# When queued expert blocks, result indices and result fetches are let into the turns of a hand-planned graph and mixture-of-experts kernel

## The chip, the cores and the metric

The kernel runs on one core of one Trainium2 chip. The metric is device time in microseconds; the kernel before takes 2568.56 us, the median of three runs (2566.20 to 2574.96).

## The reference, cut to what matters

Two layers are computed for 12,500 nodes of 256 features. The first gathers a row for each of 212,500 edges, weighs it, sums the rows by destination, multiplies by a 256x256 matrix and adds the result to `x`. The second sends each node to two of eight experts.

```python
msgs = features[edge_src] * edge_weight[:, None]
agg = jax.ops.segment_sum(msgs, edge_dst, num_segments=N_NODES, indices_are_sorted=True)
x = x + einsum('ni,oi->no', agg, W) + b            # features = layernorm(x)

logits = xf @ gate_w + gate_b                      # xf = layernorm(x)
top2_vals, top2_idx = top_k(softmax(logits), 2)
# for each of 8 experts, with its weight we (0 where it was not chosen):
h = gelu(xf @ w1 + bb1)                            # 256 -> 512
acc = acc + we[:, None] * (h @ w2 + bb2)           # 512 -> 256
x = x + acc
```

## The kernel before, in words

**Edges.** The edges come in 208 groups of 1024. For group g GpSimd issues eight indirect DMAs (L523, `gather`) that fetch 8x128 rows into one of three buffers; TensorE multiplies them with a one-hot, weighted `spread` matrix (L885, `sums`), 16 matmuls a group. GpSimd may gather group g only when TensorE has summed group g-3.

**Nodes.** When the edges of a 128-node tile are summed, the tile goes through the 256x256 matrix (`linear`), layer norm and the router (`gate`, `softmax`, `choose`, `place`). Tiles are routed in 17 parts of 8 to 2 tiles (`PARTS`), and the parts form three epochs (`EPOCH_SIZES`). `place(k)` works out where each node of part k goes in its two experts' queues, and `list_items(k)` lists the blocks of 128 queue slots that are then full.

**Sorting.** After that each tile of the part is sorted by expert on TensorE, one tile a turn (`sort`), stored to a staging area in HBM by ScalarE's queue (L1129), and copied from there, one DMA for each expert's run, into the experts' queues `slots` by the queue of the sync engine SP (L504, `copy_some_runs`; from tile 92 on half of them by GpSimd). SP waits for the tile's staging store and for the landing of the runs of the tile before. After an epoch's last tile SP waits for its runs and writes eight blank tails (L671, `fill_tails`).

**Items.** An item is one block of 128 slots of one expert; there are 217, of which epochs 0, 1 and 2 hold 0-114, 115-181 and 182-216. SP loads the block and the expert's first weights (L688 and L691, `load_xi`); before the first item of a part it waits until every run of the part (and at an epoch's end every tail) has landed. TensorE transposes the block (L949, `turn_xi`), makes the hidden layer (L962, `up`), ScalarE applies Gelu, and TensorE makes the output (L978, `down`); VectorE adds the bias and weighs it (`result`). ScalarE stores results of the first two epochs to `yq`; those of the last are scattered by GpSimd (L551).

**Fetching results.** For the 84 tiles of the first two epochs VectorE works out which row of `yq` holds each of a node's two results (L1604 to L1608, `index_results`), GpSimd fetches them with two indirect DMAs a tile (L564, `gather_results`), VectorE adds them (L1612, L1614) and SP stores the output.

**The plan.** Nothing of this order is found at run time. `plan` fills a list of turns, and every engine goes through its own part of each turn in order. Turn tau gathers group tau, sums group tau-1 and adds group tau-2; it is `busy` while tau < 208. 225 turns are planned. A step `(a, b, c, entering)` is one move of the item pipeline: SP loads item `entering`, TensorE transposes item c, multiplies item b up and item a down. So an item that enters in one step is transposed in the next. A busy turn has one step, and two in an even turn while more than 6 listed items wait. In a busy turn TensorE does the first step before the group's `sums` and the second after them. SP's order in a busy turn is: output stores, `load_xi`, node rows for fetched tiles, the next `x` tile, and last the copies of the tile that was sorted (`send`). A part is open for its items a number of turns after `sent_at`, the turn in which its last tile's copies are issued; that number is `ITEM_LAG`, and it is 1, or 3 at an epoch's end.

The parts of epoch 0 are sent in turns 26, 45, 62, 79, 96, 113 and 130, and their first items (0, 4, 20, 36, 52, 68 and 84) enter in turns 28, 47, 64, 81, 98, 115 and 134. VectorE indexes one tile a turn in turns 126 to 179 and 190 to 207 and the last twelve in 208 to 210; GpSimd fetches one tile a turn in turns 160 to 207 (48 tiles) and the other 36 in batches from turn 210 to 219.

Of the kernel before, what the change touches and what calls it, by code (L numbers as in the profile page):

```python
# [23 lines left out]
NG = -(-E_EDGES // GROUP)  # L24
# [22 lines left out]
PART_OF = [k for k, n in enumerate(SIZES) for _ in range(n)]  # L47
NK = len(PARTS)
NE = len(EPOCH_SIZES)
EPOCH_OF = [m for m, e in enumerate(EPOCH_SIZES) for _ in e]  # L50
# [4 lines left out]
BATCH, BATCHES, LATE_BATCH = 4, 3, 4  # L55
# [6 lines left out]
FIRST_ITEM = [sum(EPOCH_ITEMS[:m]) for m in range(NE + 1)]  # L62
# [4 lines left out]
STAGES = 3  # L67

SHARED = (range(0, 4), range(4, 8))

ITEM_LAG = (1, 3)
XI = 6
XB = 3
W1B = 4
# [17 lines left out]
def ends_epoch(k):  # L92
    return k == NK - 1 or EPOCH_OF[k + 1] != EPOCH_OF[k]
# [6 lines left out]
def sure_items(k):  # L100

    m = EPOCH_OF[k]
    if ends_epoch(k):
        return FIRST_ITEM[m + 1]
    return FIRST_ITEM[m] + max(0, (2 * (PARTS[k][1] - EPOCH_TILES[m]) * P - NX * (P - 1)) // P)
# [54 lines left out]
def plan(with_sums):  # L160
# [3 lines left out]
    part_done, sent_at = {}, {}  # L164
    soft_at, choose_at, place_at = {}, {}, {}
    send_next, item_next, fetch_next, result_at = 0, 0, 0, {}
    stored, batch, first_batched, keep_next = 0, 0, -1, LATE
    listed_at, index_at, index_next = {}, {}, 0
    lin_at, gate_at, refill_at = {}, {}, {}
    while True:  # L170
# [5 lines left out]
        busy = t.busy = with_sums and tau < NG  # L176
# [16 lines left out]
        if gate < NT and gate in lin_at and lin_at[gate] < tau:  # L193
            k = PART_OF[gate]
# [39 lines left out]
        if turns and turns[-1].sort >= 0:  # L234
            t.stage = turns[-1].sort
            if t.stage == PARTS[PART_OF[t.stage]][1] - 1:
                sent_at[PART_OF[t.stage]] = tau
        open_to = max([sure_items(k) for k in sent_at if sent_at[k] + (ITEM_LAG[ends_epoch(k)] if busy else 0) < tau], default=0)
        waiting = open_to - item_next
        n_steps = (1 + (waiting > 6 and tau % 2 == 0)) if busy else 2 if NK - 1 not in sent_at else 3  # L240
        for _ in range(n_steps):
# [24 lines left out]
        if t.listing >= 0:  # L266
            listed_at[t.listing] = tau
        while index_next < LATE and len(t.index) < (1 if busy else BATCH):
            last_part = max(k for k in range(NK) if EPOCH_OF[k] == EPOCH_OF[PART_OF[index_next]])
            if not listed_at.get(last_part, tau) + 4 < tau:  # L270
                break
            index_at[index_next] = tau
            t.index.append(index_next)
            index_next += 1
        all_sent = sent_at.get(NK - 1, tau) < tau
        most = 1 if busy else BATCH if tau >= NG + 2 or not with_sums else 0
        while fetch_next < LATE and len(t.fetches) < most:
            last_result = result_at.get(FIRST_ITEM[EPOCH_OF[PART_OF[fetch_next]] + 1] - 1, tau)
            if not max(index_at.get(fetch_next, tau), last_result + (1 if busy else 0)) < tau - (1 if busy else 0):
                break  # L280
            if not busy and first_batched < 0:
                if stored < fetch_next:
                    break
                first_batched = fetch_next
            t.fetches.append(fetch_next)
            fetch_next += 1
# [11 lines left out]


(PLAN, FIRST_BATCHED), (PLAN_GENERAL, GENERAL_BATCHED) = plan(True), plan(False)  # L300
FIRST_SHARED = min(u for t in PLAN if not t.busy for u in ([t.stage] if t.stage >= 0 else []) + t.quick)

# [15 lines left out]
def build(nc, x, src, dst, wgt_in, first, last, gnn_wT_in, gnn_b, gate_w, gate_b, w1_in, b1_in, w2_in, b2, out):  # L318
# [13 lines left out]
    with ExitStack() as s:  # L332
# [139 lines left out]
        def batch_loads(plan, n):  # L472

            return sum(len(t.fetches) for t in plan if 0 <= t.batch <= n and t.batch % BATCHES == n % BATCHES)
# [38 lines left out]
        def _(pool):  # L513
# [52 lines left out]
            def gather_batch(plan, t, fast, first_batched):  # L566
                q = t.batch % BATCHES
                if t.batch == 0:
                    if fast:
                        pool.wait_ge(summed, NG)  # L570
                    if first_batched:
                        pool.wait_ge(res_ready, first_batched)
                if t.batch >= BATCHES:
                    pool.wait_ge(batch_out[q], 16 * batch_loads(plan, t.batch - BATCHES))
                for u in t.fetches:
                    gather_results(u, pairs[(u - first_batched) % TB], batch_got[q])
# [1233 lines left out]
```

## Time and profile before

| | |
|---|---|
| median of three runs | 2568.56 us |
| the profiled execution | 2568.56 us, its span 2566.9 us |
| mean granted TensorE clock | 0.91 |
| last matmul of the 208 groups ends | 2308.4 us |
| last scatter of a result is issued | 2541.5 us |

The span runs from the first to the last instruction; 1.7 us of the profiled execution's time lie around it. Times in the rows count from the span's start. PE is TensorE, PEld its weight loads, DVE is VectorE, ACT ScalarE, POOL GpSimd, and SPq a DMA issued by SP. In the timeline a line is a run of like instructions: start, how long the run took, engine, line, operation, count, and in brackets the idle time before it and what ended it.

### The profile page before, as it was taken

How to read it: one execution, taken by the hardware profiler on the slowest of the kernel's cores; microseconds unless marked ns; L12 is line 12 of the kernel's file. 1: busy time of each engine (PE TensorE's matmuls, PEld its weight loads, DVE VectorE, ACT ScalarE, POOL GpSimd, SP SyncE). 2: the span in 40 equal slices, each digit the busy share in tenths (PEclk: the TensorE clock that was granted, in tenths of full speed). 3: DMA queues.
4: the chain of work that ended last, by engine and by line, in shares of the span. 5: the costliest groups of instructions: out<-in, count | busy, mean ns of one | idle time of the engine just before them, and what ended most of it. 6: DMA issues, size and time to landing. Idle time of an engine off the chain costs nothing.

```text
span 2566.9 us, 46927 instructions
## 1 busy us (share of the span) xinstructions
PE 2069.9 (81%) x11178; PEld 1625.8 (63%) x11179; DVE 1591.4 (62%) x6566; ACT 653.7 (25%) x1900; POOL 1802.5 (70%) x1909
## 2 busy tenths in 40 slices
PE   4666786688899889888897899896978878886595
PEld 2444564477677677765775678674757666765485
DVE  7888546446565465465666756776776656776344
ACT  3332111122222122221321223221223222232131
POOL 7665777777777777777767767577777777752473
PEclk8776888899999999998999999998989889998797
DMA  8766755867868879778788699597889788795696
GB/s 285 250 206 211 233 176 167 258 217 250 292 215 272 262 222 293 255 233 271 221 263 274 200 302 299 171 307 251 272 275 315 230 272 281 262 284 199 221 370 227
DMA packets 304350, 646.04 MB, mean 252 GB/s; under 512 B 62536, under 2 KB 197226, under 8 KB 291402
## 3 DMA queue, kind: packets, MB, share of 16 engines
q1 hardware_dynamic: 145320, 325.55, 37.4%
q0 software_dynamic: 90384, 248.17, 32.2%
q10 hardware_dynamic: 68370, 69.23, 7.7%
q8 instruction: 100, 1.64, 0.3%
q14 instruction: 176, 1.44, 0.2%
HBM read 543.70 MB, written 208.20 MB: 293 GB/s over the span
## 4 chain that ended last, share of the span: by engine, by line
POOL 26%; PE 19%; DVE 18%; issue 14%; DMA 11%; SPq 11%; ACT 1%; DVEq 1%; ACTq 0%; POOLq 0%
POOL rows L523 22%; SPq L504 8%; PE bank L885 7%; DMA slots<-stage 5%; PE bank L978 5%; PE bank L962 4%; DMA stage<-sorted_x 3%; POOL got L564 2%; DVE spread L1366 2%; DVE bn L1345 2%; SPq L454 1%; PE bank L905 1%; DVE pre_bn L1322 1%; DVE square_n L1413 1%; POOL rows L564 1%
## 5 line engine op out<-in xcount | busy, mean ns | idle before, releaser
L523 POOL DMA_INDIRECT rows<-xhat,src_t x1488 | 1423.0, 956 | 500.8 <-issue 446.2
L885 PE MATMUL bank<-rows,spread 128*80 128x256 f32 x3328 | 870.4, 421 | 163.4 <-DMA rows<-xhat,src_t 70.8
L885 PEld LDWEIGHTS bank<-rows,spread 128*80 128x80 f32 x3328 | 548.7, 168 | 445.7 <-issue 200.7
L978 PE MATMUL bank<-w,hT 128*128 x1736 | 439.1, 398 | 46.3 <-DVE y_sb L1593 29.0
L962 PEld LDWEIGHTS bank<-xiT,w 128*128 128x128 f32 x3472 | 423.9, 193 | 28.6 <-issue 8.2
L962 PE MATMUL bank<-xiT,w 128*128 128x128 f32 x3472 | 427.7, 277 | 9.8 <-ACT xiT L1150 5.6
L1166 ACT ACTIVATE hT<-bank,b1T 128x128 f32<-128x128 f32 x868 | 247.6, 368 | 672.7 <-PE bank L962 455.5
L978 PEld LDWEIGHTS bank<-w,hT 128*128 128x128 f32 x1736 | 326.8, 198 | 101.0 <-issue 61.7
L1379 DVE TENSOR_TENSOR acc<-acc,bank 128x160 f32 x208 | 66.9, 322 | 506.8 <-PE bank L875 455.7
L1366 DVE TENSOR_SCALAR spread<-iota_w,dst_rel,wgt 128x80 f32<-128x80 f32 x1488 | 366.2, 338 | 0.2
L523 POOL DMA_INDIRECT rows<-in_x,src_t x176 | 168.4, 957 | 75.9 <-issue 51.0
L1590 DVE TENSOR_TENSOR y_sb<-bank,b2B 128x256 f32<-128x256 f32 x217 | 91.5, 422 | 181.2 <-PE bank L978 171.6
L1110 ACT ACTIVATE sums_n<-bank 80x256 f32<-80x256 f32 x186 | 69.7, 375 | 385.8 <-PE bank L885 385.6
L913 PE MATMUL bank<-xs,sort_mask 128*128 128x272 f32 x392 | 133.5, 423 | 29.7 <-DVE sort_mask L1532 25.6
L1116 ACT ACTIVATE xs<-x_t,shift,rstd 128x256 f32<-128x256 f32 x98 | 59.3, 605 | 344.2 <-DVE shift L1416 340.0
L564 POOL DMA_INDIRECT got<-yq,gather_i x120 | 115.7, 964 | 36.6 <-issue 36.3
L875 PE MATMUL bank<-ident,sums_n 80*128 80x80 f32 x416 | 68.6, 247 | 82.1 <-ACT sums_n L1108 51.0
L905 PE MATMUL bank<-gnn_wT,acc 128*128 128x256 f32 x392 | 109.5, 404 | 19.9 <-DVE acc L1379 19.9
L1123 ACT ACTIVATE sorted_x<-bank 128x272 f32<-128x272 f32 x196 | 77.4, 395 | 169.9 <-PE bank L913 158.1
L875 PEld LDWEIGHTS bank<-ident,sums_n 80*128 80x128 f32 x416 | 49.3, 144 | 106.8 <-ACT sums_n L1108 53.9
L949 PE MATMUL bank<-ident,xi 128*128 128x128 f32 x434 | 85.3, 279 | 36.5 <-DMA xi<-slots 36.5
L933 PEld LDWEIGHTS bank<-gate_wS,xnT 128*128 128x128 f32 x392 | 59.5, 208 | 83.6 <-ACT xnT L1140 80.8
(191 smaller groups left out, 1893.3 us busy)
## 6 DMA issues: line engine op xcount, KB each, us to landing
w<-in_w SPq DMA_DIRECT2D x217, 512.0 KB
slots<-stage SPq DMA_DIRECT2D x760, 136.0 KB
xi<-slots SPq DMA_DIRECT2D x217, 136.0 KB
stage<-sorted_x ACTq DMA_DIRECT2D x98, 272.0 KB
rows<-xhat,src_t POOLq DMA_INDIRECT x1488
yq<-y_sb ACTq DMA_DIRECT2D x182, 128.0 KB
x_t<-in_x SPq DMA_DIRECT2D x97, 128.0 KB
x_d<-x_t ACTq DMA_DIRECT2D x97, 128.0 KB
```

The lines of the kernel that those rows point to most:

```text
L504: eng.dma_start(slots[bass.ds(b, P), :], stages[t % STAGES][bass.ds(a, P), :]).then_inc(done, 16)
L523: pool.indirect_dma_start(rows[q][:, c, :], None, x if g < RAW else xhat, bass.IndirectOffsetOnAxis(ap=src_t[:, g * CG + c:g * CG + c + 1] ...
L564: pool.indirect_dma_start(to[:, c, :], None, yq[0:FIRST_ITEM[EPOCH_OF[PART_OF[t]] + 1] * P], bass.IndirectOffsetOnAxis(ap=gather_i[:, t, c ...
L875: done = nc.tensor.transpose(B_TURN[:, k * W:(k + 1) * W], sums_n[:, k * P:(k + 1) * P], ident[0:W, 0:W])
L885: done = nc.tensor.matmul(B_SUM[0:W, 0:D], spread[g % 2][:, c, :], rows[q][:, c, :], start=c == 0, stop=c == CG - 1)
L905: done = nc.tensor.matmul(B_NODE[:, 0:D], tile(t)[:, k, :], gnn_wT[:, k, :], start=k == 0, stop=k == KD - 1)
L913: nc.tensor.matmul(B_SORT[:, 0:XW], sort_mask[t % 2][:, h * P:(h + 1) * P], xs[:, t % XR, :], start=True, stop=True).then_inc(sort_done, 1)
L962: done = nc.tensor.matmul(bank[:, j * P:(j + 1) * P], w1[:, i % W1B, b, j * P:(j + 1) * P], xiT[i % 2][:, b, :], start=b == 0, stop=b == K ...
L978: done = nc.tensor.matmul(bank[:, 0:D], hT[i % 2][:, j, :], w2[:, bass.ds(e, 1), j, :].rearrange("p o f -> p (o f)"), start=j == 0, stop=j ...
L1166: done = nc.scalar.activation(hT[i % 2][:, j, :], bank[:, j * P:(j + 1) * P], ACT.Gelu, bias=b1T[:, bass.ds(e * KH + j, 1)])
L1366: done = nc.vector.tensor_scalar(spread[g % 2][:, c, :], iota_w[:], dst_rel[:, g * CG + c:g * CG + c + 1], w8[:, c:c + 1] if g < RAW else ...
L1590: nc.vector.tensor_tensor(y_sb[i % YB][:], bank[:, 0:D], b2B[:, bass.ds(e, 1), :].rearrange("p o f -> p (o f)"), op=ALU.add).then_inc(y_bi ...
```

## The change: when a part opens, and when results are indexed and fetched

Four conditions of `plan` are replaced; no instruction of any engine is changed.

```diff
-ITEM_LAG = (1, 3)
...
-        open_to = max([sure_items(k) for k in sent_at if sent_at[k] + (ITEM_LAG[ends_epoch(k)] if busy else 0) < tau], default=0)
+        open_to = max([sure_items(k) for k in sent_at if sent_at[k] < tau], default=0)
...
-            last_part = max(k for k in range(NK) if EPOCH_OF[k] == EPOCH_OF[PART_OF[index_next]])
-            if not listed_at.get(last_part, tau) + 4 < tau:
+            if not result_at.get(FIRST_ITEM[EPOCH_OF[PART_OF[index_next]] + 1] - 1, tau) < tau:
                 break
...
-        most = 1 if busy else BATCH if tau >= NG + 2 or not with_sums else 0
+        most = 1 if busy else BATCH if all_sent or not with_sums else 0
         while fetch_next < LATE and len(t.fetches) < most:
-            last_result = result_at.get(FIRST_ITEM[EPOCH_OF[PART_OF[fetch_next]] + 1] - 1, tau)
-            if not max(index_at.get(fetch_next, tau), last_result + (1 if busy else 0)) < tau - (1 if busy else 0):
+            if not index_at.get(fetch_next, tau) < tau - (2 if busy else 0):
                 break
```

- A part opens in the turn after it is sent, at an epoch's end too.
- A tile is indexed once the last result of its epoch is stored, and no longer five turns after the epoch's last list.
- A tile is fetched in a busy turn three turns after it was indexed; after the busy turns the fetches in batches wait until the last part is sent.

## Rows read from the trace of the kernel before

**Rows 1.** The page, busy time, share of the span and instructions of each engine.
```profile
PE 2069.9 (81%) x11178; PEld 1625.8 (63%) x11179; DVE 1591.4 (62%) x6566; ACT 653.7 (25%) x1900; POOL 1802.5 (70%) x1909
```

**Rows 2.** GpSimd's groups by line in 279-1466, 1466-1674, 1674-2291 us: busy, mean ns | idle.
```profile
L523 POOL DMA_INDIRECT rows<-xhat,src_t x936 | 893.4, 954 | 293.2 <-issue 282.7 <-PE bank L885 10.5
...
L523 POOL DMA_INDIRECT rows<-xhat,src_t x144 | 136.4, 947 | 72.2 <-issue 40.7 <-PE bank L885 31.5
...
L523 POOL DMA_INDIRECT rows<-xhat,src_t x392 | 378.1, 965 | 119.4 <-issue 118.5 <-PE bank L885 0.3 <-DVE gather_i L1608 0.3
L564 POOL DMA_INDIRECT got<-yq,gather_i x94 | 90.7, 965 | 28.6 <-issue 28.3 <-DVE res L1614 0.3
```

**Rows 3.** GpSimd's timeline, first gathers of groups 107, 124 and 158.
```profile
1117.72 0.94 POOL L523 DMA_INDIRECT rows<-xhat,src_t  x1 [2.56 <-PE bank L885]
...
1294.88 0.94 POOL L523 DMA_INDIRECT rows<-xhat,src_t  x1 [5.64 <-PE bank L885]
...
1664.55 0.94 POOL L523 DMA_INDIRECT rows<-xhat,src_t  x1 [8.44 <-PE bank L885]
```

**Rows 4.** The timeline of SP, TensorE and GpSimd, turns 80-82 and 88.
```profile
852.19 3.65 PE L885 MATMUL bank<-rows,spread 128*80 128x256 f32 x16 [1.62 <-issue]
...
853.71 5.96 SPq L504 DMA_DIRECT2D slots<-stage  x8
...
859.74 5.34 PE L885 MATMUL bank<-rows,spread 128*80 128x256 f32 x16 [1.16 <-issue]
...
863.61 0.35 SPq L688 DMA_DIRECT2D xi<-slots  x1
...
866.65 0.38 PE L949 MATMUL bank<-ident,xi 128*128 128x128 f32 x2
...
937.65 5.91 PE L885 MATMUL bank<-rows,spread 128*80 128x256 f32 x16 [1.60 <-issue]
...
944.21 0.95 POOL L523 DMA_INDIRECT rows<-xhat,src_t  x1 [0.30 <-issue]
```

**Rows 5.** The same timeline where parts 2, 5 and 6 open.
```profile
686.14 5.34 PE L885 MATMUL bank<-rows,spread 128*80 128x256 f32 x16 [1.33 <-DMA rows<-xhat,src_t]
...
689.48 0.35 SPq L688 DMA_DIRECT2D xi<-slots  x1
...
692.42 0.44 PE L949 MATMUL bank<-ident,xi 128*128 128x128 f32 x2 [0.94 <-DMA xi<-slots]
...
1206.28 6.41 PE L885 MATMUL bank<-rows,spread 128*80 128x256 f32 x16 [1.11 <-issue]
...
1209.80 0.35 SPq L688 DMA_DIRECT2D xi<-slots  x1
...
1384.38 3.65 PE L885 MATMUL bank<-rows,spread 128*80 128x256 f32 x16 [1.26 <-issue]
...
1394.48 0.36 SPq L688 DMA_DIRECT2D xi<-slots  x1
...
1399.94 5.17 PE L885 MATMUL bank<-rows,spread 128*80 128x256 f32 x16 [2.22 <-DMA rows<-xhat,src_t]
```

**Rows 6.** VectorE's groups by line and shape, the index of an epoch-1 tile.
```profile
L1604 DVE SCALAR_TENSOR_TENSOR item_hit<-item_all,block_of,item_row 128x67 f32<-128x67 f32 x60 | 17.2, 286 | 1.4
...
L1606 DVE TENSOR_REDUCE item_of<-item_hit 128x1 f32<-128x67 f32 x60 | 13.4, 223 | 2.1
```

**Rows 7.** The timeline of TensorE and GpSimd after the busy turns.
```profile
2415.96 0.69 PE L949 MATMUL bank<-ident,xi 128*128 128x128 f32 x2 [18.65 <-DMA xi<-slots]
2416.81 3.65 PE L978 MATMUL bank<-w,hT 128*128 x8 [0.16 <-issue]
...
2541.52 0.96 POOL L551 DMA_INDIRECT results<-y_sb,result_i  x1 [0.77 <-DVE y_sb L1593]
```

**Rows 8.** Busy time by engine in windows; after PE, PEld, DVE, ACT, POOL: granted clock.
```profile
2400.00:2420.00 20.00, 3.88 (x10) 2.86 (x11) 0.00 (x0) 0.38 (x1) 15.08 (x18) 0.50 0.84 265
...
2460.00:2480.00 20.00, 20.00 (x143) 18.86 (x143) 10.88 (x33) 7.18 (x26) 15.14 (x16) 1.00 1.06 384
```

## The prediction

> **What bounds the kernel now.** The first view is the page. TensorE is busy 81% of the span and GpSimd 70% [rows 1], and neither number says who sets the pace. The second view is GpSimd's groups by line, in three stretches [rows 2]. Look at what the idle time is put down to. From 279 to 1466 us GpSimd issues 936 gathers; of its 293.2 us idle, 10.5 are waits for TensorE and the rest is 0.3 us of issue before each. A gather so costs (893.4 + 282.7) / 936 = 1.26 us, a group 10.05 us, and GpSimd never rests: it is the pace. From 1674 to 2291 it is again, with the result fetches between its gathers: (378.1 + 90.7 + 119.4 + 28.6) / 486 = 1.27 us each, so 2.54 us for a tile. Only between, from 1466 to 1674, does it wait for TensorE, 31.5 us. The third view is GpSimd's timeline at those waits [rows 3]: 2.56 us ahead of group 107, 5.64 ahead of 124, 8.44 ahead of 158, each soon after a turn with `place`, when TensorE has fallen three groups behind. Elsewhere TensorE is behind by less, and a wait of TensorE costs nothing there until it uses that up. So the question for each edit is: how far does TensorE fall behind, and has GpSimd run out of free buffers at the next `place`?
>
> The fourth view is SP and TensorE together where a part opens [rows 4, 5]. SP issues the last copies of part 3 at 853.71-859.67 and loads its first block at 863.61, once they have landed; TensorE transposes it at 866.65. This is 15 us after the turn in which the copies are planned: SP is behind the plan. The first item is on TensorE's program in turn 82, just after it has landed.
>
> **The plan after the change.** I worked `plan` through with the new conditions. It has 224 turns. Parts 0 to 5 open one turn earlier (27, 46, 63, 80, 97, 114) and part 6 three (131); later parts one or two. 181 items enter before turn 208 and not 179. The index runs in turns 155 to 208 (one a turn, 54 tiles), and 30 tiles are indexed in turns 211 to 218. Busy turns fetch 50 tiles from turn 158 on, not 48 from 160; the batches run in turns 212 to 220.
>
> **Part openings.** SP can't load earlier than it does: it waits for landings, not for the plan. Only TensorE's demand moves up. From issue to use a block takes 692.42 - 689.48 = 2.9 us, where TensorE waited for it [rows 5].
> - *Part 3* opens in an even turn with two steps, so its block is transposed in turn 80 itself, after `sums` of group 79, which end at 852.19 + 3.65 = 855.8 [rows 4]. It comes at 866.5. TensorE waits 10.7 us, and next owes `up` of the item, 2 us or more. `sums` of turn 81 starts not at 859.74 [rows 4] but near 872, 12.5 us late. From that sum to the one of turn 88 TensorE takes (937.65 - 859.74) / 7 = 11.1 us a turn and GpSimd's groups 10.05, so nothing is won back. At the next `place` the sum of turn 88 ends at 937.65 + 5.91 = 943.6 and the gather that needs its buffer starts at 944.21 [rows 4]: no slack. Price 12.5 us (bounds: 0 if the lateness is absorbed, 15 with `up` slow).
> - *Part 5* is alike: even turn, block issued at 1209.80, `sums` at 1206.28 moves by as much, and GpSimd already waits 5.64 us at the next `place` [rows 3, 5]. 12.5 us (0 to 15).
> - *Parts 2 and 4* open in an odd turn with one step; the block is transposed in the first step of the next turn, ahead of `sums`. For part 2 that is at 692.4 and not after it, so `sums` at 686.14 [rows 5] starts at about 693, 7 us late. The plan then has one step less in the `place` turn, worth about 3. 3.5 us each (0 to 6).
> - *Part 1* opens in an even turn too, but just after waits for rows; 2 us, between nothing and part 2's bound of 6. *Part 0* is far from a `place`: nothing; its cover is GpSimd's lead, and without it the 7 us of part 2.
> - *Part 6* ends an epoch, so the load comes after the tails, at 1394.48 [rows 5]. TensorE now wants it in turn 132, ahead of `sums` at 1384.38, and gets it at 1397.4: 14 us late. From here TensorE is the bound up to 1664, where GpSimd waits 8.44 us [rows 3]. In that stretch it does three items more (four from the early turns, one less in turn 154), at most 3.64 us each (26 matmuls an item, 143 in 20 us [rows 8]); I take 3. Against that: the group at 1399.94 waits 2.22 us for rows and takes 5.17 instead of 3.65 us [rows 5], 3.7 us that go, and VectorE's index leaves the `place` turn 138, about 3. 14 + 9 - 4 - 3 = 16 us (5 to 20).
> - *Later parts* find items still queued; two items more before turn 206 bring TensorE near GpSimd's limit: 2.5 us (0 to 5).
>
> The first step of the argument could be wrong on TensorE's speed: after the wait of 18.65 us its eight matmuls take 3.65 us, the granted clock being 0.50, the 1.2 GHz level, against 1.00 later [rows 7, 8]. The Trainium skill, "TensorE: Matmul & The Clock Gate", section "What's actually happening", has it that the throttled clock is the default and only activity lifts it. By that each new wait also slows the turn behind it: with 2 or 3 us more at parts 3, 5 and 6 the total would be near 2630 and not 2622.
>
> **Fetches.** Two more tiles in busy turns, where GpSimd is the pace: 2 x 2.54 = 5 us (0 if TensorE is).
>
> **Index.** In busy turns it is hidden behind TensorE and GpSimd either way; uncovered it would be 1.5 us a turn. After the last group 30 tiles x 2 x (286 + 223) ns [rows 6] and two small operations a tile, which I put at the reduce's 223 ns at most, come to 31 + 13 = 44 us for VectorE, some 6 us in each of seven turns. GpSimd has 3 scatters and 8 fetches in such a turn, 11 x 1.27 = 14 us. VectorE is busy 10.88 of 20 us there now [rows 8], 7.6 in 14, so 13.6 of 14: hidden, but barely (0 to 15).
>
> **After the last group.** Two items fewer: 2 x 3.64 = 7 us off. The last batch is added and stored a turn later than before against the scatters, behind the last result: it needs two adds of two tiles, two stores and their landing, where the scatter issued at 2541.52 [rows 7] needs only its landing; 3 us. Net -4.5 (-8 to +3; what GpSimd has more in fetches is in the gaps between its last scatters). The wait of 18.65 us stays, since it hangs on the last tiles' copies.
>
> **The sum**: 12.5 + 12.5 + 7 + 2 + 16 + 2.5 + 5 - 4.5 = 53 us on the profiled 2568.56 us (which is the median too): 2622.
>
> **The rivals.**
> - *The waits are absorbed.* If TensorE makes up its lateness before each `place`, the openings cost 0 to 3 each. For it: `sums` of part 2's turn waits 1.33 us for rows [rows 5], which is slack. Against it: between the openings of parts 3 and 5 and the next `place` TensorE loses ground already [rows 3, 4]. Then +5 - 4.5, a part of part 6 (8) and a few: 2568 to 2585, say 2580.
> - *Faster.* The same absorption, at part 6 too, which needs SP's copies to be a turn ahead of where rows 4 and 5 show them. Then three items fill idle turns 131 to 133, GpSimd's 31.5 us of waits shrink by the 4 + 3 above, fetches cost 5, and the tail gives 7: about 2560. It decides if blocks land before TensorE asks; in the rows they are 7 to 15 us late.
> - *VectorE becomes the bound at the end.* If the index isn't hidden, 15 us come on top: 2637.
> - *No change in effect*: the parts' terms happen to meet the tail's gain. 2569.
>
> **How the numbers follow.** Forecast as summed 0.60, absorbed 0.17 (a third of it within 0.3%), faster 0.08, VectorE as bound 0.12, no effect 0.03. 0.3%, 8 us, is what measurement of this kernel can tell. The range is 2578 to 2645: the low end takes half of the absorbed case, the high end VectorE's case and the slow clock. Faster 0.08, same 0.09, slower 0.83.
>
> **What would show it.** TensorE's waits on `DMA xi<-slots` rise by some 45 us, with waits of about 10 at parts 3 and 5 and 14 at part 6; GpSimd's waits for TensorE from 279 to 1466 us rise from 10.5 to over 40; TensorE's mean clock falls. Wrong if GpSimd's waits stay as they are, or if the growth lies behind the last group.

## The result, and the profile after

The changed kernel takes 2642.14 us, the kernel before 2571.06 us in the runs beside it: the ratio is 1.0282, 95% interval 1.0261 to 1.0302, so some 72 us slower. One execution at a mean granted clock of 0.55 (3464.66 us) is left out of that. The forecast was 2622 us, from 2578 to 2645: slower, as it came, 20 us short and 3 us under the upper end of the range. The profiled execution took 2648.2 us, 6 above its median, where that of before lay 2.5 below its own; so the two traces differ by 79.6 us, and the accounts below add up to that. Lines of the changed kernel stand 4 lower: its gathers are L519, its sums L881.

The page of the changed kernel, busy times, then the gathers, and from the groups by line and shape TensorE's transposes of blocks, in the changed kernel and then in the one before. Columns are busy us, mean ns of one, and idle before with its releaser.

```profile
PE 2072.6 (78%) x11178; PEld 1629.8 (62%) x11179; DVE 1590.4 (60%) x6566; ACT 655.6 (25%) x1900; POOL 1809.6 (68%) x1909
...
L519 POOL DMA_INDIRECT rows<-xhat,src_t x1488 | 1428.1, 960 | 561.3 <-issue 441.1
```

```profile
L945 PE MATMUL bank<-ident,xi 128*128 128x128 f32 x434 | 86.7, 282 | 121.9 <-DMA xi<-slots 121.9
```

```profile
L949 PE MATMUL bank<-ident,xi 128*128 128x128 f32 x434 | 85.3, 279 | 36.5 <-DMA xi<-slots 36.5
```

Against [rows 1] no engine has more work (TensorE 2.7 us more, VectorE 1.0 less, GpSimd 7.1 more): what grew is waiting. TensorE's waits for blocks rose from 36.5 to 121.9 us. The next fences say where they lie. First the transposes between the 25th group and the end of epoch 0, in the kernel before and in the changed one, how long TensorE sat idle ahead of them, and how often.

```profile
L949 PE MATMUL bank<-ident,xi x186: 270/272/421, 330.2 to 1469.3; 128*128 128x128 f32 x186
  DMA xi<-slots: 1.2, 2
```

```profile
L945 PE MATMUL bank<-ident,xi x184: 270/272/476, 330.7 to 1496.7; 128*128 128x128 f32 x184
  DMA xi<-slots: 76.0, 7
```

GpSimd's groups by line in the changed kernel, for the same three lots of gathers as in [rows 2], here 280-1535, 1535-1742 and 1742-2364 us.

```profile
L519 POOL DMA_INDIRECT rows<-xhat,src_t x936 | 896.2, 957 | 354.9 <-issue 277.7 <-PE bank L881 77.2
...
L519 POOL DMA_INDIRECT rows<-xhat,src_t x144 | 137.8, 957 | 70.6 <-issue 41.4 <-PE bank L881 29.3
...
L519 POOL DMA_INDIRECT rows<-xhat,src_t x392 | 378.9, 967 | 121.7 <-issue 117.7 <-PE bank L881 3.1 <-DVE gather_i L1604 0.9
L560 POOL DMA_INDIRECT got<-yq,gather_i x96 | 92.4, 963 | 29.3 <-issue 28.7 <-DVE res L1610 0.3 <-DVE gather_i L1604 0.3
```

The gathers cost what they did, 0.96 us each. In the first lot GpSimd's waits for TensorE went from 10.5 to 77.2 us, and that lot ends 68 us later. In the second they stayed (31.5 and 29.3), in the third 3 us came. So most of the loss, 68 of 79.6 us, is made by 1535 us, in the stretch of parts 0 to 6.

The opening of part 3 in the changed kernel, which answers to [rows 4]: the sum of turn 80, SP's last copies, its load of the first block, the transposes, `up`, the sum of turn 81 and the gather behind it, and further on the sum of turn 88 and the gather that needs its buffer.

```profile
868.58 3.65 PE L881 MATMUL bank<-rows,spread 128*80 128x256 f32 x16 [1.56 <-issue]
...
869.36 5.96 SPq L500 DMA_DIRECT2D slots<-stage  x8
...
879.36 0.35 SPq L684 DMA_DIRECT2D xi<-slots  x1
...
881.67 0.69 PE L945 MATMUL bank<-ident,xi 128*128 128x128 f32 x2 [9.44 <-DMA xi<-slots]
...
884.79 3.79 PE L958 MATMUL bank<-xiT,w 128*128 128x128 f32 x16 [2.43 <-DMA w<-in_w]
...
891.27 5.04 PE L881 MATMUL bank<-rows,spread 128*80 128x256 f32 x16
...
896.59 0.95 POOL L519 DMA_INDIRECT rows<-xhat,src_t  x1 [5.06 <-PE bank L881]
...
970.14 6.55 PE L881 MATMUL bank<-rows,spread 128*80 128x256 f32 x16 [1.85 <-issue]
...
976.97 0.95 POOL L519 DMA_INDIRECT rows<-xhat,src_t  x1 [8.15 <-PE bank L881]
```

The copies are issued at 869.36 to 875.3, 15.7 us later than before, as the whole kernel is by then; the block is used 12.3 us after the first of them, much as before (853.71 to 866.65 is 12.9). But TensorE now asks 9.44 us too early. It waits, then waits 2.43 us more for the item's weights, and then runs `up` in 3.79 us. Against before, the sum of turn 80 ends 16.4 us later (872.2 and 855.8), that of turn 81 already 31.2 (896.3 and 865.1), and that of turn 88 33.1 (976.7 and 943.6): nothing is won back in eight turns. GpSimd, which ends 15 us later over this part, meets a third of that at once: the first gather of group 83 waits 5.06 us at 896.59. Its free buffers hold off the rest until the `place` of turn 87, where a gather at 959.09 waits 2.08 us and the one that had 0.30 us ahead of it waits 8.15.

Part 6, the end of the epoch, in the changed kernel: SP's last copies, its blank tails, the load, TensorE's transposes and sum, and GpSimd's next gather.

```profile
1417.65 3.65 PE L881 MATMUL bank<-rows,spread 128*80 128x256 f32 x16 [1.55 <-issue]
...
1424.42 5.96 SPq L500 DMA_DIRECT2D slots<-stage  x8
...
1434.38 4.44 SPq L667 DMA_DIRECT2D slots<-blank  x8
...
1443.45 0.36 SPq L684 DMA_DIRECT2D xi<-slots  x1
...
1446.38 0.69 PE L945 MATMUL bank<-ident,xi 128*128 128x128 f32 x2 [23.38 <-DMA xi<-slots]
...
1447.58 5.08 PE L881 MATMUL bank<-rows,spread 128*80 128x256 f32 x16
...
1452.93 0.95 POOL L519 DMA_INDIRECT rows<-xhat,src_t  x1 [9.18 <-PE bank L881]
```

The wait is 23.38 us, for three landings one after another: copies, tails, block. The other openings: TensorE waits 11.6 us at part 0, only 2.4 at part 1, 10.9 at part 2, 7.4 at part 4, 10.9 at part 5.

### The profile page after: what moved, and what is told of

Its sections match the earlier page's. It is cut to its first block, busy times and chain, and to the rows that moved or that the text cites. A ratio compares the mean times of both kernels' runs of the same rounds, so it can differ in the third digit from the quotient of the medians.

```text
span 2646.6 us, 46928 instructions
## 1 busy us (share of the span) xinstructions
PE 2072.6 (78%) x11178; PEld 1629.8 (62%) x11179; DVE 1590.4 (60%) x6566; ACT 655.6 (25%) x1900; POOL 1809.6 (68%) x1909
## 3 DMA queue, kind: packets, MB, share of 16 engines
q0 software_dynamic: 90384, 248.17, 31.5%
## 4 chain that ended last, share of the span: by engine, by line
PE 27%; DVE 20%; DMA 16%; SPq 15%; issue 11%; POOL 9%; ACT 1%; DVEq 1%; ACTq 0%; POOLq 0%
SPq L500 13%; DMA slots<-stage 10%; PE bank L881 9%; POOL rows L519 8%; PE bank L974 7%; PE bank L958 6%; DMA stage<-sorted_x 3%; DVE spread L1362 2%; DVE bn L1341 1%; PE bank L901 1%; POOL got L560 1%; DMA xi<-slots 1%; SPq L450 1%; PE bank L945 1%; DVE square_n L1409 1%
## 5 line engine op out<-in xcount | busy, mean ns | idle before, releaser
L519 POOL DMA_INDIRECT rows<-xhat,src_t x1488 | 1428.1, 960 | 561.3 <-issue 441.1
L881 PE MATMUL bank<-rows,spread 128*80 128x256 f32 x3328 | 869.7, 421 | 150.0 <-issue 77.9
L881 PEld LDWEIGHTS bank<-rows,spread 128*80 128x80 f32 x3328 | 549.4, 169 | 431.9 <-issue 210.6
L958 PE MATMUL bank<-xiT,w 128*128 128x128 f32 x3472 | 432.7, 279 | 11.6 <-DMA w<-in_w 5.8
L519 POOL DMA_INDIRECT rows<-in_x,src_t x176 | 169.1, 961 | 77.6 <-issue 51.1
L945 PE MATMUL bank<-ident,xi 128*128 128x128 f32 x434 | 86.7, 282 | 121.9 <-DMA xi<-slots 121.9
L909 PE MATMUL bank<-xs,sort_mask 128*128 128x272 f32 x392 | 132.5, 421 | 31.2 <-DVE sort_mask L1528 27.1
L945 PEld LDWEIGHTS bank<-ident,xi 128*128 128x128 f32 x434 | 56.3, 145 | 132.0 <-DMA xi<-slots 125.5
L1146 ACT ACTIVATE xiT<-bank 128x256 f32<-128x256 f32 x217 | 86.8, 400 | 149.6 <-PE bank L945 149.2
```

Source lines behind the costliest of these rows:

```text
L519: pool.indirect_dma_start(rows[q][:, c, :], None, x if g < RAW else xhat, bass.IndirectOffsetOnAxis(ap=src_t[:, g * CG + c:g * CG + c + 1] ...
L881: done = nc.tensor.matmul(B_SUM[0:W, 0:D], spread[g % 2][:, c, :], rows[q][:, c, :], start=c == 0, stop=c == CG - 1)
L909: nc.tensor.matmul(B_SORT[:, 0:XW], sort_mask[t % 2][:, h * P:(h + 1) * P], xs[:, t % XR, :], start=True, stop=True).then_inc(sort_done, 1)
L945: done = nc.tensor.transpose(B_XI[:, b * P:(b + 1) * P], xi[i % XI][:, b * P:(b + 1) * P], ident[:])
L958: done = nc.tensor.matmul(bank[:, j * P:(j + 1) * P], w1[:, i % W1B, b, j * P:(j + 1) * P], xiT[i % 2][:, b, :], start=b == 0, stop=b == K ...
```

## The experiments

All are timed beside the kernel before on the same chip, and ratios are against that. "Us" is the ratio's part of before's median there (2574 to 2578 us).

**All openings early, old index.** The kernel before with one line changed.

```diff
-ITEM_LAG = (1, 3)
+ITEM_LAG = (0, 0)
```

> The kernel before with one edit: every part opens in the turn after it is sent, as in the changed kernel; the index stays as it was before. My theory (the copies of a part land too late for the earlier turn, TensorE waits for the first block of each part and GpSimd runs out of free buffers at the next place turn) puts nearly the whole difference of 71 us here, since GpSimd's delays in the changed kernel arise at the openings: 5.5 at part 1, 10.5 at part 2, 15 at part 3, 7.5 at part 4, 8 at part 5, 16 at part 6, 3 later, and only 5 at the fetches. So 2565 + 66 = some 2630 to 2640. Rival, the index and the fetches carry it (VectorE and GpSimd crowded in the last turns): no more than 20 us here, below 2590, and the rest in late_index.

Measured: 2639.93 us, ratio 1.0253 (1.0213 to 1.0293), 65 us, as expected. The openings carry nine tenths of the change. TensorE's waits for blocks are 107.4 us in this trace. With the items the plan also moves fetches: 51 lie in busy turns, from turn 157, and 48 before. At [rows 2]'s 2.54 us each that is about 8 of the 65 us.

**Only the inner parts early**, `ITEM_LAG = (0, 3)`.

> The kernel before with only the inner parts one turn earlier (lag 0 in place of 1); epoch ends keep their lag of 3. My theory: the sum of GpSimd's delays at parts 1 to 5 in the changed kernel, 5.5 + 10.5 + 15 + 7.5 + 8.3 = 47 us, so about 2615. Rival, that one turn is made up for before the next place and only the epoch end counts: under 10 us, about 2575.

Measured: 2618.22 us, ratio 1.0155 (1.0118 to 1.0191), 40 us, with an interval of 30 to 49 about it. Waits for blocks in the stretch of the parts: 60.6 us in six waits. The 47 us that I expected are just inside.

**Only the epoch ends early**, `ITEM_LAG = (1, 0)`.

> The kernel before with only the epoch ends two turns earlier than their cover (lag 0 in place of 3); inner parts keep lag 1. My theory: GpSimd's delay at part 6 in the changed kernel, 16 us, and up to 3 for later ends: about 2585. Rival, that the epoch end is what costs and the inner parts are made up for: 50 us or more, above 2615. With lag_03 the two should add up to lag_00 if the delays are independent of one another: 47 + 18 = 65.

Measured: 2590.9 us, ratio 1.0057 (1.0037 to 1.0076), 15 us. In its trace the inner parts are as before and one wait has come; copies, tails, load, transposes:

```profile
1377.35 5.96 SPq L504 DMA_DIRECT2D slots<-stage  x8
...
1387.50 4.72 SPq L671 DMA_DIRECT2D slots<-blank  x8
...
1395.93 0.36 SPq L688 DMA_DIRECT2D xi<-slots  x1
...
1398.59 0.69 PE L949 MATMUL bank<-ident,xi 128*128 128x128 f32 x2 [16.43 <-DMA xi<-slots]
```

One wait of 16.43 us, and a loss of 15. The loss isn't that wait alone: 50 fetches lie in busy turns here, from turn 158, two more than before or about 5 us, so the opening itself may cost as little as 10. With the inner parts' 40 the 15 makes 55 of 65; the intervals of the three together leave room for the rest.

**Parts 2 and 4 alone, parts 1, 3 and 5 alone** (the second with `(1, 3, 5)` in the diff). This pair asks for the price of an opening by its kind, since the record priced parts 2 and 4 at 3.5 us each.

```diff
-... sent_at[k] + (ITEM_LAG[ends_epoch(k)] if busy else 0) < tau], default=0)
+... sent_at[k] + (0 if k in (2, 4) else ITEM_LAG[ends_epoch(k)] if busy else 0) < tau], default=0)
```

> The kernel before with only parts 2 and 4 opened one turn earlier, the two whose openings fall on an odd turn with one step. On record as 3.5 us each, 7 together, since the place turn was to have one step less, worth 3. From the changed kernel's trace, where GpSimd is 10.5 us later behind part 2 and 7.5 behind part 4: 18 us, 2593. Rival, the price on record: 7 us, 2582; then the delays of the changed kernel are mostly a carry from the openings before.

Measured: 2596.25 us, ratio 1.0075 (1.0053 to 1.0098), 19 us.

> The kernel before with only parts 1, 3 and 5 opened one turn earlier (even turns with two steps). On record as 2 + 12.5 + 12.5 = 27 us; from the changed kernel's trace 5.5 + 15 + 8.3 = 29 us, less whatever of the 5.5 at part 1 is no effect of the change, since the kernel with the old lags showed 4 there too: 25 to 29, about 2601. Together with the other kernel of this pair it should give the 40 us of lag_03. Rival, a single late opening is made up for before the next one, since the neighbours are on time: under 12 us.

Measured: 2606.07 us, ratio 1.0112 (1.0087 to 1.0137), 29 us. The mean of an opening is 10 us, in an odd turn (19 for two) as in an even one (29 for three). Together they make 48, where all five made 40 (30 to 49). The price on record for parts 2 and 4, 7 us, is refuted: 19, from 14 to 25. Part 2's opening in the first of the two traces, copies, load and transposes:

```profile
683.65 5.96 SPq L504 DMA_DIRECT2D slots<-stage  x8
...
693.80 0.35 SPq L688 DMA_DIRECT2D xi<-slots  x1
...
696.04 0.69 PE L949 MATMUL bank<-ident,xi 128*128 128x128 f32 x2 [7.70 <-DMA xi<-slots]
```

and GpSimd's waits around the `place` that follows:

```profile
735.82 0.94 POOL L523 DMA_INDIRECT rows<-xhat,src_t  x1 [1.41 <-PE bank L885]
756.88 0.96 POOL L523 DMA_INDIRECT rows<-xhat,src_t  x1 [1.34 <-PE bank L885]
771.04 0.94 POOL L523 DMA_INDIRECT rows<-xhat,src_t  x1 [4.45 <-PE bank L885]
786.96 0.94 POOL L523 DMA_INDIRECT rows<-xhat,src_t  x1 [5.61 <-PE bank L885]
```

A wait of 7.70 us comes out again, 40 to 90 us later, in four waits that leave GpSimd 13 us later than in the kernel before. That is more than the wait; but TensorE's sum of turn 63, ahead of the opening and with equal plans, was already 4.5 us later in this trace.

**Every part one turn later than before**, `ITEM_LAG = (2, 4)`.

> The kernel before with every part opened one turn later than before: lags of 2 and 4 turns in place of 1 and 3. My theory: with lag 1 a part's block lands just before TensorE asks, so most of the lateness is covered already; one more turn takes away what little is left of TensorE's waits for blocks (36.5 us, half of it at the very end), and shifts a few items behind the last group, at 3.6 us each: -5 to +8, about 2577. Rival, that cover is short in before as well, as with lag 0: 20 us or more faster, 2555.

Measured: 2585.95 us, ratio 1.0047 (1.0028 to 1.0066), 12 us slower. The waits for blocks in the stretch of the parts are nil, but before they were only 1.2 us: nothing was left to win. The 12 us are more than the 8 that I allowed. Its profiled execution lay 5.7 us under its median, so the trace doesn't split them well; one item more and one fetch more behind the last group, 3.6 + 2.5 us, are half of it. So the old lag of one turn is the shortest that covers SP's copies, and the best of the three.

**A fourth row buffer.** If GpSimd pays only when its buffers run out, one more should take up to 10 us from each opening.

```diff
-R = 3
+R = 4
...
-XI = 6
+XI = 5
...
-CB = 6
+CB = 4
```

`XI` is the ring of loaded blocks and `CB` that of fetched results, not of staging tiles as the next text calls it. Two more places each, for fetched pairs and for node rows, are taken from the fourth row buffer.

> The kernel before with four row buffers for GpSimd's gathers and not three; the space comes from one buffer fewer for loaded blocks (5, not 6) and two fewer of the staging tiles (4, not 6). My theory (GpSimd sets the pace in the busy turns and loses time only where TensorE is three groups behind at a place turn) lets GpSimd run one group further: its waits for TensorE, 10.5 us between 279 and 1466 and 31.5 us between 1466 and 1674, shrink, and some 10 to 35 us go: 2540 to 2565. Rival, TensorE's own work sets the time in 1466 to 1674 and the buffer only moves the wait: same as before, 2575. If the two smaller buffer rings cost something, it shows in the control with three row buffers.

Measured: 2552.66 us, ratio 0.9925 (0.9895 to 0.9954), 19 us faster. The control with the two smaller rings and three row buffers has no time, as these rings leave 12 places where the tiles of the last epoch need 14; what these rings do alone stays open.

> The changed kernel with four row buffers, edited as before_r4. My theory: TensorE's waits for each part's first block stay (some 85 us more on them than before), but GpSimd can go on for one group of 10 us more before it stops, so of the delays at parts 1 to 6 (5.5, 10.5, 15, 7.5, 8.3, 16) each loses up to 10 unless TensorE's lateness is never made up; about half of the 71 us goes: 2595 to 2615. Rival, TensorE never wins its lateness back between openings, so a further buffer helps once only: 10 us off, 2635. Second rival, the waits do not act by the buffers at all: unchanged, 2645.

Measured: 2640.49 us, ratio 1.0249 (1.0232 to 1.0266), 64 us slower than before. I expected half of the 71 us to go, and 7 went, against the two rivals' 10 and none. The buffer gives the kernel before 19 us and the changed one 2 to 7 (by the medians, 2642.14 and 2640.49, and by the ratios). With four buffers in both, the change so costs 88 us (2640.49 against 2552.66), more than with three. GpSimd's gathers of groups 25 to 141 with four buffers, in the kernel before and in the changed one:

```profile
L523 POOL DMA_INDIRECT rows<-xhat,src_t x936 | 894.7, 956 | 285.7 <-issue 283.7 <-PE bank L885 1.2 <-PE bank L889 0.9
```

```profile
L519 POOL DMA_INDIRECT rows<-xhat,src_t x936 | 894.3, 955 | 355.7 <-issue 277.6 <-PE bank L881 75.6 <-PE bank L885 2.4
```

and TensorE's sum of turn 121 in the same two:

```profile
1263.11 3.65 PE L885 MATMUL bank<-rows,spread 128*80 128x256 f32 x16 [0.30 <-issue]
```

```profile
1322.43 3.83 PE L881 MATMUL bank<-rows,spread 128*80 128x256 f32 x16
```

With four buffers GpSimd waits as long in the changed kernel (75.6 us) as with three (77.2). In the changed kernel the sum of turn 121 ends at 1326.3 us with four buffers and at 1324.4 with three, so the fourth does nothing for TensorE here; in the kernel before it ends at 1266.8 and 1273.9. TensorE so is 59.5 us behind with four, where with three it is 50.4. The loss is TensorE's own, and buffers mostly choose the turn in which GpSimd meets it. This corrects my reading that GpSimd alone is the pace: TensorE is busy for 781 of the 900 us from 500 to 1400 in the kernel before, and wins little back while items are queued. One rival is left: the smaller rings might cost the changed kernel more than the kernel before, and no run parts them from the buffer.

**Old openings, new index and fetches.** The changed kernel with lags 1 and 3 put back.

```diff
-... for k in sent_at if sent_at[k] < tau], default=0)
+... for k in sent_at if sent_at[k] + ((1, 3)[ends_epoch(k)] if busy else 0) < tau], default=0)
```

> The changed kernel with the old lags of 1 and 3 turns: what is left of the change is the later index (from turn 158, 34 tiles of it after the busy turns), its fetches and batches. My theory: the openings cost nothing, 47 fetches lie in busy turns where before 48 did, the index after the busy turns is hidden behind GpSimd; 2565 -3 to +3. Rival, VectorE becomes the bound after the busy turns: 34 tiles of index there cost 10 to 15 us, about 2580; the 80 us would then be shared between this and the openings.

Measured: 2582.42 us, ratio 1.0024 (1.0007 to 1.0041), 6 us slower, between my -3 to +3 and the rival's 10 to 15. With the 65 us of the openings it makes the 71. Its trace takes 272.4 us from the last sum to the end, the kernel before 258.5. GpSimd's scatters after the last group, first in the kernel before, then here, and then in the changed kernel:

```profile
L551 POOL DMA_INDIRECT results<-y_sb,result_i x35 | 34.4, 982 | 25.5 <-DVE y_sb L1593 18.8 <-issue 6.7
```

```profile
L547 POOL DMA_INDIRECT results<-y_sb,result_i x35 | 34.3, 979 | 34.2 <-DVE y_sb L1589 29.9 <-issue 4.3
```

```profile
L547 POOL DMA_INDIRECT results<-y_sb,result_i x35 | 34.8, 993 | 43.8 <-DVE y_sb L1589 39.2 <-issue 4.6
```

The scatters' waits for VectorE's results rise from 18.8 to 29.9 and 39.2 us, with 34 and 31 tiles of index after the last group and not 12; with early openings but the old index they are 21.8. That speaks for the index standing in the way of results. It doesn't show it, since the next kernels have no index there and wait no less.

**The index moved the other way**: none before turn 157, then two tiles a turn, none after the last group.

```diff
-        while index_next < LATE and len(t.index) < (1 if busy else BATCH):
+        while index_next < LATE and len(t.index) < (0 if tau < 157 else 2 if busy else BATCH):
```

> The kernel before with the index of results begun in turn 157 and not 126, two tiles a turn; so that none is left after the last group (before: 12 tiles), while the fetches stay. My theory: between turns 126 and 157 VectorE's index delays TensorE's evictions (late_index won some 5 to 9 us there), and after the last group each tile of index delays a result that GpSimd waits for (late_index lost 14 us there with 22 tiles more): 5 to 12 us faster, 2567. Rival, VectorE's work is hidden everywhere and the differences seen are noise of one profile: same as before, 2575.

Measured: 2578.98 us, ratio 1.0009 (0.9993 to 1.0024): no change. But the rival's reason, that it is hidden everywhere, isn't the right one. From the last sum to the end its trace takes 241.4 us and not 258.5, 17 us less, though the scatters wait as long as before (19.4 us). And ahead of the last sum GpSimd waits for TensorE, in 389 gathers from 1675 us on, where it waited 0.3 us in [rows 2]:

```profile
L551 POOL DMA_INDIRECT results<-y_sb,result_i x35 | 34.1, 974 | 26.4 <-DVE y_sb L1593 19.4 <-issue 7.0
...
L523 POOL DMA_INDIRECT rows<-xhat,src_t x389 | 372.7, 958 | 139.6 <-issue 115.2 <-PE bank L885 23.5 <-DVE gather_i L1608 0.9
```

What the end wins, those turns lose, and I had expected 5 to 12 us of gain. TensorE's waits for VectorE grew there too: for `y_sb` from 3.6 to 8.5 us, for `acc` from 8.0 to 10.7, for `pos` from 10.5 to 13.8. That is 11 of the 22 us by which the last sum is late; how the rest came about is open.

**Four buffers and the index moved.** The two edits together, and then a milder one (`1 if tau < 189 else 2 if busy else BATCH`).

> The kernel before with both four row buffers (which alone gave a ratio of 0.9925) and the index as in index2. If the two act in different places they add up: 19 + 8 = 27 us faster, 2548. Rival, both take away the same waits of GpSimd in turns 126 to 160: no more than the 19 us.

Measured: 2571.6 us, ratio 0.9979 (0.9964 to 0.9993), 5 us faster where 27 were expected: the index took 14 of the buffer's 19.

> The kernel before with the four row buffers of before_r4 and two tiles of index a turn from turn 189 on only, so that no index is left after the last group and turns 126 to 188 stay as they were. From the two index kernels: begun at 157 with two a turn, the sums fell behind by some 24 us between turns 161 and 208 and the part after the last group became 17 us shorter. By that, two a turn in 190 to 204 costs 8 to 12 us and wins the 17: 5 to 9 us on top of the ratio of 0.9925, 2547 to 2552 against a before of 2575. Rival, each tile of index costs VectorE's time to whoever waits, wherever it lies, and moving twelve of them wins nothing: as before_r4, 0.9925.

Measured: 2556.34 us, ratio 0.9933 (0.9917 to 0.995), 17 us faster; as with the buffer alone, which was the rival. Its scatters wait 28.4 us without any index after the last group, and those of the kernel with the buffer alone 24.2 us with twelve tiles. So these waits don't follow the index alone, and what it costs there stays open. The fastest kernels of the study are this one and the one before with four row buffers, 0.9933 and 0.9925, not told apart.

## Why the prediction was right, and which terms were off

**SP's copies are late, and the lag was what covered them.** Right. The first block of a part is used no sooner than 12 to 13 us after the first of its last copies is issued (22 at the epoch's end), TensorE asks a turn earlier, and [rows 5]'s 0.94 us of waiting at part 2 is now 10.9. Putting back the lags alone takes 65 of 71 us away. The size was not: TensorE's waits were to rise by some 45 us and rose by 85. Of that 11.6 are part 0's, which cost next to nothing, as forecast (TensorE's sum was 8.2 us late in turn 28 and 2.7 in turn 30); parts 2 and 6 waited 4 and 9 us longer than forecast, and some 10 came after 1500 us. GpSimd's waits for TensorE were to be over 40 us, and were 77.2.

**The prices**, by how much later GpSimd's gathers run on either side of each opening in the changed kernel's trace:

| term | on record | trace | by experiment |
|---|---|---|---|
| part 0 | 0 | 1 | |
| part 1 | 2 | 5.5 | with 3 and 5: 29 |
| part 2 | 3.5 | 10.5 | with 4: 19 |
| part 3 | 12.5 | 15 | |
| part 4 | 3.5 | 7.5 | |
| part 5 | 12.5 | 8.3 | |
| part 6 | 16 | 16.4 | 15, with two fetches |
| fetches in busy turns | 5 | 5.4 | |
| later parts | 2.5 | 2.7 | |
| after the last gather | -4.5 | +6.6 | |

With 0.7 us at the start the trace's column makes 79.6, against 53 on record. Of the 26.6 between, 11 are parts 2 and 4 and 11 lie after the last gather. The range's upper end was set for the latter and for the slow clock, not for the former, so it is partly luck that 2642 stayed under it.

- *Parts 2 and 4* are the largest miss among the openings: 18 us where 7 stood. The step that failed is "one step less in the `place` turn, worth about 3", taken off a lateness of 7. Little was given back, though the turn does have one step less: at part 2 TensorE's lateness fell by 2 us, from 18.7 in turn 68 to 16.7 in turn 74. And the lateness was more (a wait of 10.9 us and a slow start).
- *Part 3* was 2.5 us dearer than forecast, though its wait was 1.3 shorter (9.44 for 10.7): 2.43 for the item's weights, which the sum had not got, and 1.84 because `up` ran slowly. *Part 5* had the wait forecast (10.9 us), but TensorE had won back 3.8 us since turn 108, so GpSimd met only 8.3 of it.
- *Part 1* can't be read from one trace: the kernel with the old lags, whose plan up to turn 125 is that of before, was 4 us later there too, and 3 us later again behind part 2. Opened early with parts 3 and 5 it did cost: a wait of 7.3 us in that trace.
- *Part 6*: the total is right by two errors. The wait was 23.4 us and not 14, since TensorE, out of items, had won back 9 us on SP by then (its lateness fell from 49 to 40 us between turns 117 and 131, SP's did not). GpSimd, which had won nothing back, met 21.5 us of it, and gained 5 at the `place` around turn 156, where 7 were taken off for the group's waits and the index.
- *After the last group*, -4.5 was wrong in sign. Of the 6.6 in the table 5.8 lie between the last gather and the last sum, which TensorE ends 78.8 us late, and 0.9 behind it. Two items fewer did shorten it: with early openings and the old index it takes 254.9 us from the last sum, against 258.5. With the late index it takes 259.4, and GpSimd's scatters wait 39.2 us for results instead of 21.8. This is the direction of the rival "VectorE becomes the bound at the end", at a third of its 15 us; that VectorE's index is the cause is argued, not shown, as above.
- The rival "waits are absorbed" holds at part 0 alone. The argument against it rested on GpSimd having no slack at the next `place`; with a fourth buffer it has, and the loss is no smaller (88 us for 71).

**The clock.** TensorE's granted clock around the wait of part 3 and that of part 6. Columns are the stretch, its length, busy us of PE, PEld, DVE, ACT and POOL, then PEclk, DMA share and GB/s.

```profile
870.00:880.00 10.00, 2.23 (x11) 1.26 (x9) 1.97 (x12) 0.00 (x0) 7.56 (x9) 0.85 0.71 215
880.00:890.00 10.00, 5.59 (x24) 4.80 (x24) 1.02 (x5) 2.42 (x8) 7.56 (x9) 0.50 0.95 316
890.00:900.00 10.00, 9.75 (x48) 7.82 (x49) 2.79 (x13) 2.32 (x8) 4.03 (x5) 0.80 0.72 223
1436.00:1446.00 10.00, 0.00 (x0) 0.00 (x0) 0.00 (x0) 0.00 (x0) 5.93 (x7) 0.50 0.77 229
```

From 870 to 880 TensorE does 2.23 us of work, and from 880 to 890 it is granted 0.50, the 1.2 GHz level. The 16 `up` matmuls at 884.79 take 3.79 us; the next ones, at 896.15, take 1.95. At part 6 the clock is 0.50 over the wait, and the sum behind it takes 5.08 us, where the one ahead of the copies took 3.65. The mean clock fell from 0.91 to 0.897. That agrees with the Trainium skill, "TensorE: Matmul & The Clock Gate", section "What's actually happening", by which the throttled clock is the default and activity lifts it. The prediction had put that beside its sum, at near 2630; with it the forecast would have been 8 us nearer. Since the mean of the clock is taken over idle time too, the fall is not itself a price; the 1.84 us of `up` is one.

## What to carry to other kernels

A turn of distance between a producer and its consumer is worth what the transfer is late, not what the plan says: read when the first block lands against when it is asked for, and shorten the distance only where there is room. Where two engines both nearly fill their turns, as here, a wait on either is paid nearly in full, and a buffer more between them moves the place of payment and doesn't make the sum smaller (71 us with three buffers in both kernels, 88 with four). Work that looks hidden behind an engine in the average (the index on VectorE) must be held against each result that the next engine waits for. Moving it won nothing in any kernel here, though in one trace the stretch after the last sum was 17 us shorter.

## What the runs showed of the hardware that I had not expected

- A wait of 9.44 us was followed by an `up` at half speed (3.79 us against 1.95 for 16 matmuls), so that wait of TensorE cost a fifth more than its length, 1.84 us on 9.44. The prediction had weighed 2 to 3 us for it.
- Traces of equal plans drift apart: the kernel with the old openings, which plans turns 0 to 125 just as before, gathered group 101 10 us later than before did. Prices of single openings from one pair of traces are good to a few microseconds at best, and the pair of kernels with parts 2 and 4, and 1, 3 and 5, was needed to price them.
